# Attention stage of a graph network: the transposed one-hot of the key rows made by VectorE from bfloat16 rows with four buffers

## The edit

The keys are also rounded to bfloat16 (whole numbers up to 128), and stored in this type. The key rows have four buffers in place of two. ScalarE's two passes go; VectorE makes the transposed one-hot with one comparison, between two of its other operations of the tick. ScalarE issues the load ahead of the copy of the keys, and its exponential and its copy have other places in its pipeline.

```diff
@@ lists @@
+        key16 = ph.sb("key16", [P, KKC, P], BF16)
...
-            sp.wait_ge(s_made, KEY)
-            sp.dma_start(T.key.rearrange("(p k) e -> p k e", k=KKC), key[:, :, :]).then_inc(s_st, 16)
+            sp.wait_ge(s_made, LOC)
+            sp.dma_start(T.key.rearrange("(p k) e -> p k e", k=KKC), key16[:, :, :]).then_inc(s_st, 16)
...
+            dve.wait_ge(s_made, KEY)
+            L.link(dve.tensor_copy(key16[:, :, :], key[:, :, :]))
@@ relation_attention @@
-        keyrow = ph.sb("keyrow", [P, 2, U * P])
-        away = ph.sb("away", [P, U * P])
+        keyrow = ph.sb("keyrow", [P, RG, U * P], BF16)
...
+            def spread(j, b):
+                dve.wait_ge(s_kr[b], filled(j, b, RG, 16))
+                if past(j, RG):
+                    dve.wait_ge(s_dst, j - RG + 1)
+                settle(dve, K)
+                dve.tensor_scalar(keyT[:, b, :], keyrow[:, b, :], K.part1[:, 0:1], None, ALU.is_equal).then_inc(s_kT, 1)
+
...
                     if has(4) and u == 1:
                         weigh(t - 4, slot(4))
+                    if has(1) and u == 2:
+                        spread(t - 1, slot(1))
                     if has(3):
                         select(t - 3, slot(3), u - 1)
...
             def load(j, b):
-                if past(j, 2):
-                    act.wait_ge(s_away, j - 1)
+                if past(j, RG):
+                    act.wait_ge(s_kT, j - RG + 1)
                     settle(act, K)
-                act.dma_start(keyrow[:, b % 2, :], key[ds(j, 1), :].to_broadcast([P, U * P])).then_inc(s_kr[b % 2], 16)
-
-            def spread(j, b):
-                act.wait_ge(s_kr[b % 2], filled(j, b, 2, 16) if isinstance(j, int) else (j - b % 2) * 8 + 16)
-                if past(j, 1):
-                    act.wait_ge(s_kT, j)
-                act.activation(away[:, :], keyrow[:, b % 2, :], ACT.Abs, bias=K.part1[:, 0:1], scale=-1.0).then_inc(s_away, 1)
-                if past(j, RG):
-                    act.wait_ge(s_dst, j - RG + 1)
-                act.wait_ge(s_away, j + 1)
-                act.activation(keyT[:, b, :], away[:, :], ACT.Relu, bias=K.ones[:, 0:1], scale=-1.0).then_inc(s_kT, 1)
-
-            pipeline(act, GROUPS, RG, [(4, exponentials), (1, spread), (1, keep), (0, load)])
+                act.dma_start(keyrow[:, b, :], key[ds(j, 1), :].to_broadcast([P, U * P])).then_inc(s_kr[b], 16)
+
+            pipeline(act, GROUPS, RG, [(5, exponentials), (0, load), (2, keep)])
```

More of the change, by code:

```diff
@@ L834, in relation_attention @@
         s_xe = [ph.sem(f"xe{b}") for b in range(RG)]
-        s_kr = [ph.sem(f"kr{b}") for b in range(2)]
-        s_key, s_kh, s_away, s_kT, s_dst, s_sc, s_arg, s_p, s_px, s_sum, s_acc = (
-            ph.sem(n) for n in ("key", "kh", "away", "kT", "dst", "sc", "arg", "p", "px", "sum", "acc"))
+        s_kr = [ph.sem(f"kr{b}") for b in range(RG)]
+        s_key, s_kh, s_kT, s_dst, s_sc, s_arg, s_p, s_px, s_sum, s_acc = (
+            ph.sem(n) for n in ("key", "kh", "kT", "dst", "sc", "arg", "p", "px", "sum", "acc"))
         block = ph.block()
@@ L1750, in build @@
     inner = lambda name, shape, dt=F32: nc.dram_tensor(name, shape, dt, kind="Internal").ap()
-    T.blk, T.begin, T.key = inner("blk", (NB, 3 * P)), inner("begin", (NB // G, G * P)), inner("key", (P * KKC, P))
+    T.blk, T.begin, T.key = inner("blk", (NB, 3 * P)), inner("begin", (NB // G, G * P)), inner("key", (P * KKC, P), BF16)
     T.ksched_w, T.ksched_e = inner("ksched_w", (P * KKC,), I32), inner("ksched_e", (P * KKC,), I32)
```

## What the kernel has to compute

```python
x = (node_inp @ W).reshape(N, H, D)
es = jnp.einsum('nhd,hd->nh', x, a_s)
ed = jnp.einsum('nhd,hd->nh', x, a_d)
logit = jax.nn.leaky_relu(es[src] + ed[dst], NEG_SLOPE)
...
p = jnp.exp(logit - mx[dst]) * mask[:, None]
den = jax.ops.segment_sum(p, dst, num_segments=N)
alpha = p / jnp.where(den > 0, den, 1.0)[dst]
msg = alpha[..., None] * x[src]
out = jax.ops.segment_sum(msg, dst, num_segments=N)
```

## Baseline

| | |
|---|---|
| median of three runs | 6560.36 us |
| the profiled execution's own time | 6575.29 us |
| its span | 6573.0 us |
| attention stage, from its first to its last key row | 1747.4 to 2890 us, 257 groups |
| busy in the stretch 1747 to 2893 us | TensorE 706.66, VectorE 616.54, ScalarE 456.26, GpSimd 677.34 us |
| granted TensorE clock in that stretch | 0.50 |
| DMA engines busy in it | 0.47, 125 GB/s |
| load of a key row, issue to landing | 3.0 / 3.3 / 3.8 us (least, median, most) |
| SyncE's queue, waiting for `px` in 1800 to 2850 us | 409.8 us in 235 waits |

### One profiled run, no edit

How to read it: one execution, slowest core, us unless ns; L and a number is a source line. 1 busy time by engine, 2 the same in 40 slices (tenths; PEclk the granted TensorE clock), 3 DMA queues, 4 the chain that set the end, 5 groups by cost and what they waited for, 6 DMA issues and landing times. The chain is left out here.

```text
span 6573.0 us, 100822 instructions
## 1 busy us (share of the span) xinstructions
PE 3619.9 (55%) x16911; PEld 2553.8 (39%) x16912; DVE 3418.4 (52%) x10966; ACT 1254.7 (19%) x3300; POOL 4231.1 (64%) x3995
## 2 busy tenths in 40 slices
PE   0332222222166666643577777777777767777767
PEld 0121111111155555533344444444444444444446
DVE  4632222222355555568765566666566556665654
ACT  0210000000143333333321111111111111111112
POOL 3056666665455555563158888888888888888870
PEclk9665555555555555557688888888888888888889
DMA  1345454544244444441377777877787877787874
GB/s 49 104 130 124 114 125 118 127 121 111 53 126 125 124 124 124 126 159 36 94 177 170 168 166 167 171 169 168 168 169 166 170 165 166 166 171 168 169 150 128
DMA packets 917010, 908.22 MB, mean 138 GB/s; under 512 B 231003, under 2 KB 735099, under 8 KB 916759
## 3 DMA queue, kind: packets, MB, share of 16 engines
q0 software_dynamic: 238848, 434.00, 33.3%
q1 hardware_dynamic: 641111, 406.39, 22.8%
q10 hardware_dynamic: 37008, 67.39, 3.6%
HBM read 656.68 MB, written 250.64 MB: 138 GB/s over the span
## 5 line engine op out<-in xcount | busy, mean ns | idle before, releaser
L1436 POOL DMA_INDIRECT sums<-msg_bsum,msg_sidx x928 | 1554.1, 1675 | 304.8 <-issue 262.2
L1445 POOL DMA_INDIRECT msg_ga<-ab,msg_idx x928 | 955.1, 1029 | 392.7 <-issue 240.4
L685 POOL DMA_INDIRECT max_xe<-rows,max_idx x832 | 807.1, 970 | 607.1 <-ACT max_idx L723 348.2
L1578 PEld LDWEIGHTS msg_fwd_ps<-msg_onehot,msg_hid 128*128 128x128 f32 x3712 | 633.9, 224 | 1403.8 <-issue 1305.0
L1591 PE MATMUL msg_pre_ps<-msg_rw,msg_lt 128*128 128x512 f32 x1856 | 1117.7, 688 | 53.1 <-issue 30.2
L1578 PE MATMUL msg_fwd_ps<-msg_onehot,msg_hid 128*128 128x64 f32 x3712 | 626.6, 299 | 776.0 <-DVE l_fwd L1497 450.6
L861 POOL TENSOR_SCALAR att_keyhot<-k_ramp,att_keys 128x128 f32<-128x128 f32 x1028 | 679.4, 675 | 511.8 <-ACT att_keys L933 399.9
L1549 ACT ACTIVATE msg_bsum<-msg_bwd_ps 128x256 f32<-128x256 f32 x928 | 356.6, 385 | 2559.1 <-PE msg_bwd_ps L1580 1781.8
L711 DVE TENSOR_TENSOR_SCAN max_run<-max_begin,max_run,max_mT_ps 32x1024 f32<-32x1024 f32 x103 | 240.3, 2333 | 945.9 <-remote 759.7
L1580 PE MATMUL msg_bwd_ps<-msg_hid,msg_same 128*128 128x256 f32 x1856 | 706.5, 467 | 0.0
L973 PE MATMUL att_sum_ps<-att_px,att_keyhot 128*128 128x136 f32 x2056 | 559.2, 453 | 177.2 <-DVE att_px L895 175.5
(11 more groups left out here) (264 smaller groups left out, 5105.0 us busy)
## 6 DMA issues: line engine op xcount, KB each, us to landing
msg_rw<-ab SPq DMA_DIRECT2D x928, 128.0 KB
att_xe<-xe SPq DMA_DIRECT2D x1028, 72.0 KB, 1.9
att_keyrow<-key ACTq DMA_DIRECT2D x257, 256.0 KB, 3.3
xe<-max_xe SPq DMA_DIRECT2D x104, 576.0 KB
msg_lt<-in_efT SPq DMA_DIRECT2D x928, 32.0 KB
msg_ga<-ab,msg_idx POOLq DMA_INDIRECT x928
sums<-msg_bsum,msg_sidx POOLq DMA_INDIRECT x928
rows<-node_rows SPq DMA_DIRECT2D x50, 288.0 KB, 2.4
```

The lines of the kernel that those rows point to most:

```text
L685: pool.indirect_dma_start(xe[:, b, u, :], None, T.rows, bass.IndirectOffsetOnAxis(ap=idx[:, b, u:u + 1], axis=0)).then_inc(s_xe[b], 16)
L1436: pool.indirect_dma_start(T.sums[u % 2], bass.IndirectOffsetOnAxis(ap=sidx[:, b, u:u + 1], axis=0), bsum[:, b, u, :], None, compute_op=ALU ...
L1445: pool.indirect_dma_start(ga[:, b, u, :], None, T.ab, bass.IndirectOffsetOnAxis(ap=idx[:, b, u:u + 1], axis=0)).then_inc(s_ga[b], 16)
L1578: pe.matmul(fwd_ps[u % 2][:, q * WIN:(q + 1) * WIN], hid[:, b % 2, u, HID + q * P:HID + (q + 1) * P], onehot[:, b, u, :], start=True, stop ...
```

## Timing with the edit

New time over old: 0.9561, so faster.

The changed kernel takes 6276.27 us (median of eight runs, 6261.69 to 6282.79) against 6560.47 us for the kernel before (eight runs). The ratio is 0.9561, with a 95% interval of 0.9551 to 0.9572: 284 us less at the medians. The stage moved where it was forecast to, and a little further: 3.31 us for a group, where the prediction's sum gave 3.5.

A forecast was written before the change was run, and what follows sets the result against it. The prediction took ScalarE's load round (4.45 us a group) as the bound, replaced by a VectorE-TensorE round: 3.24 plus 0.25, about 3.5 us. 257 x 0.97 = about 250 us less gave 6300 us, range 6180 to 6350.

The forecast's parts named there:

- the prediction's sum: Attention stage after the change: VectorE-TensorE round of 3.24 us plus 0.25 us for register loads, about 3.5 us for a group.
- the issue behind the first pass only: ScalarE, kernel before: the next load is issued behind the first of two passes, 1.16 us into them.
- this round and its end: Attention stage: ScalarE's load round, 3.29 + 1.16 = 4.45 us for a group, is broken by issuing loads over two ticks ahead.
- the rival bound: GpSimd's four comparisons: 2.7 us, just fitting; they bound at about 3.0 us if TensorE's clock rises; no separate chance given.
- 3.24 us for that round: VectorE and TensorE: px start 2299.64 to second add's end 2302.88, where the next px could start.
- 0.25 us for the register loads of one tick in four: VectorE's wait is 1.72 instead of 0.74 us in one tick in four, 0.25 us for a mean group.
- the 0.74 us in which VectorE waited for the sums: VectorE's comparison falls into this wait; at px's 0.81 us it would stick out a little, in bfloat16 probably less.
- that case: TensorE, busier, is granted more than 0.50 clock; sums shorten, GpSimd bounds at about 3.0 us, another 120 us less.
- the low end of the range: Whole kernel: 6180 us, the fastest time in the predicted range.
- the microsecond that was forecast: Extra rounding of the keys: happens once and costs about a microsecond.

## Looking back

### Why the prediction was right

**The main cause.** The 284 us come from one thing: the load of a key row no longer lies in a round with ScalarE. Before, ScalarE's list had the next load behind both of its passes over the group before, and then ScalarE waited for it to land: 3.29 us from the issue to the use and 1.16 us from there to the next issue, 4.45 us for each of 257 groups. (The prediction put the issue behind the first pass only; in the trace it comes 0.40 us after the second one starts, and the 1.16 us are right either way.) With nothing but the load's issue moved ahead of the two passes, and float32 rows, two buffers and both ScalarE passes kept, the old kernel's ratio is 0.9549, against 0.9561 for the whole change. With the whole change in place but only one load in flight the ratio is 0.9832. The prediction named this round and its end; that step was right.

**The parts of the change that bring nothing measurable of their own.** Rows in bfloat16, four buffers and the comparison on VectorE are one way to break the round, and the order alone is another that does as well; which of these parts the changed kernel could do without wasn't taken apart. Removing 1.45 us of ScalarE's passes for each group brings nothing, since ScalarE, with both passes kept and the load moved, was busy in only 397 us of a stretch of 750 us. The load took 3.3 us (median) from issue to landing both for 256 KB before and for 128 KB after. At the same pace of the stage the bytes do show: the 256 KB loads of the old kernel with the moved issue landed after 3.7 us (median), and the DMA engines moved 167 GB/s in place of 128, but both latencies are hidden. The Trainium skill, page "DMA: Bandwidth & Descriptors", section "Anatomy of one DMA", says of loads issued by GpSimd that a small one is mostly a fixed cost of about 2.0 us with bytes at 436 GB/s on top. These loads are ScalarE's, and the trace agrees in kind (twice the bytes cost 0.4 us at the same pace) but not in size (3.3 us for 128 KB).

**What bounds the stage now.** The prediction said: px (VectorE's scaling of the edge rows), the sums on TensorE, the adds on VectorE, then the next px. That is right in three ticks of four, 3.07 us each: moving VectorE's comparison from behind px to ahead of it, with no instruction added, made them 3.33 us and cost 60 us. Halving GpSimd's comparisons, the rival bound, freed 0.55 us of GpSimd's tick; its wait grew by just that, and the ratio fell by only 0.0024. In the fourth tick, 4.13 us long, VectorE loads registers ahead of its first add, and by then the sums have been ready for some 1.07 us: there VectorE's own list bounds, and making the comparison twice, which left the other three ticks at 3.07 us, lengthened this one to 4.51 us.

**Where the sum was off.** The prediction had 3.24 us for that round and 0.25 us for the register loads of one tick in four, 3.5 us together and 250 us of gain; the trace after has 3.07 us and 0.27 us (a quarter of 4.13 - 3.07), and 3.31 us for a group on the mean of the whole stage. The mis-sized term is the round. It was read off a tick of the old kernel, where px took 0.81 us; in the changed kernel it takes 0.72 us, and the distance from px to the first add is 2.39 us instead of 2.47. The other 0.09 us is arithmetic: the end of the second add (start plus 0.29 us) was taken as the earliest start of the next px, while the trace starts it 0.20 us after the add does. The recorded lengths on VectorE overlap, so a chain is summed from start to start. 0.17 us over 257 groups are 44 us; the stage came out 293 us shorter (257 x 1.14) where 250 was forecast.

**The comparison on VectorE.** It was to fall into the 0.74 us in which VectorE waited for the sums. In three ticks of four it did: 0.41 us long, and 0.63 us of waiting is still left, since the gap between dependent adds took up some of it too. In the tick with the register loads it stands in VectorE's chain, which the prediction left out. It costs little there: with the order alone changed, and no comparison on VectorE, such a tick takes 4.03 us on the mean (1830 to 2550 us), 0.10 us less. The prediction only bounded its length, by the 0.81 us of px. The Trainium skill, page "VectorE: DVE Perf Modes", section "The perf-mode tier table", has `tensor_scalar`, the comparison's kind, on bfloat16 in SBUF at 4x and `tensor_tensor` on float32 at 1x, for 2048 elements; px's own kind isn't in that table. The trace agrees in direction: 0.41 us (median; 0.35 us with GpSimd's comparisons halved) for 512 elements against 0.72 us for px's 544. From start to start the comparison adds 0.33 us in the changed kernel.

**The clock.** The prediction left room for another 120 us if TensorE, busier, were granted more than 0.50. It was busy 73% of the stage instead of 62% and stayed at 0.50, so that case didn't come, and the low end of the range (6180 us) wasn't needed.

**The rest of the kernel.** The stage's shortening (292 us from the first to the last one-hot) is more than the 279 us by which the two profiled spans differ. The first one-hot starts 6.9 us later, and what follows the last one takes 6.1 us longer, both in code that wasn't changed but for the rounding of the keys. Over the eight traces of this study the first transposed one-hot starts anywhere from 1737.0 to 1758.6 us, so 6.9 us lie within the scatter from run to run; what the 6.1 us are wasn't looked for. The rounding delays the VectorE operation behind it by 0.8 us (233.3 against 232.5 us), about the microsecond that was forecast, and doesn't reach further: the next stage's first product starts at 280.2 us in both traces.

### What to carry to other kernels

A load whose issue stands behind its neighbour's use on the same in-order engine costs its full latency in every turn; the first thing to try is to issue it one place earlier in that engine's list, which costs no buffer here. Then find the round that takes over and price each term from start to start: work placed in one of its waits is free while the wait is there, and the same work inside of it is paid (60 us for the comparison moved into it). Look at every kind of tick for this: a second comparison was free in three ticks of four and cost 0.38 us in the fourth, where another chain bounds. An operation that stands between two dependent ones may be hidden already, so moving it out can bring nothing.

### What the runs showed of the hardware beyond that

- On VectorE the recorded length of an operation is more than it adds to a chain of neighbours: a comparison of 0.35 us adds 0.26 us and one of 0.41 us adds 0.33 us, an add of 0.28 us adds 0.20 us before px.
- Two adds to the accumulator of which the second waits for the first take 0.65 us up to px with nothing between them, and 0.68 us with a reduction of 0.35 us between them.
- On GpSimd half the columns took 0.73 of the time: a comparison of 128 columns took 603 ns and one of 64 columns 442 ns (medians).
- In the tick in which VectorE loads 16 numbers into registers, its next add starts 1.87 us after the start of the operation ahead of the loads (2306.49 to 2308.36 us in the changed kernel), and 1.88 us with the comparison made twice; the profile shows this as a wait for TensorE.
